# The second norm's reciprocal root kept in PSUM, and eight extra matmuls in each column chunk of a retention block

### Which function is being tuned?

```python
h = layer_norm(x, ln1_g, ln1_b)
q, k, v = split(h @ qkv_w + qkv_b, 3)
# per head; out_h along the image's columns, out_w along its rows
qk_h = einsum('bnhwc,bnHwc->bnhHw', q, k) * decay_h
qk_w = einsum('bnhwc,bnhWc->bnhwW', q, k) * decay_w
out  = (einsum(qk_h, v) + einsum(qk_w, v)) * 0.5
x = x + (out @ proj_w + proj_b) * gamma
h = layer_norm(x, ln2_g, ln2_b)
return x + gelu(h @ ffn_w1 + ffn_b1) @ ffn_w2 + ffn_b2
```

### What was edited?

The chain of the second norm gets a function of its own, `chain_second`. Variance plus epsilon (`var_eps2`) and the root (`root2`) now lie in columns 400 to 403 of PSUM bank 7, which the scores' 400 columns leave free; every operation of the chain has one operand there, and a copy to SBUF comes at the end. Because `scores` writes that bank, in the last stage it now waits for the chain of the strip before. `chain_first` stays as it was, with a semaphore of its own. In the column passes TensorE issues eight 128 x 128 matmuls of 112 columns between `scores` and the wait for `probs`; they go to the free columns of the chunk's output bank.

```diff
+    IDLE_WORK = 8
+        var_eps2, root2 = bank[7][:, CH:CH + T], bank[7][:, CH + T:CH + 2 * T]
...
-            def scores(b, i):
+            def scores(b, i, roots=0):
+                if roots:
+                    pe.wait_ge(shift2_done, roots)
...
             def values(b, i):
...
+                o = o_bank(i)
+                if FIRST_COL <= i < LAST_PASS:
+                    for n in range(IDLE_WORK):
+                        pe.matmul(o[:, CH:512], w_up[:, n % 2, 0, 0:P], w_up[:, 0, 1, 0:512 - CH],
+                                  start=True, stop=True, skip_group_check=True)
                 pe.wait_ge(probs_done, (chunk_no(b, i) + 1) * 2)
-                o = o_bank(i)
...
                 if s in C_SCORES:
-                    scores(b, C_SCORES[s])
+                    scores(b, C_SCORES[s], strip_no(b, s))
...
+            def chain_second(b, s):
+                n = strip_no(b, s)
+                mv, rstd, shift = mv2[:, s % 2], rstd2[:, s % 2], shift2[:, s % 2]
+                nh, t, y = neg_half[:, 0:T], newton[:, 0:T], root2
+                dve.wait_ge(mv2_done, (n + 1) * T)
+                dve.tensor_scalar(var_eps2, mv[:, :, 1], EPS, None, ALU.add).then_inc(chain2_step, 1)
+                dve.wait_ge(chain2_step, n * CHAIN2 + 1)
+                dve.tensor_scalar(y.bitcast(I32), var_eps2.bitcast(I32), -0.5, RSQRT_SEED,
+                                  ALU.mult, ALU.add).then_inc(chain2_step, 1)
+                dve.tensor_scalar(nh, var_eps2, -0.5, None, ALU.mult).then_inc(chain2_step, 1)
+                done = 3
+                for _ in range(NEWTON_STEPS):
+                    for step in (lambda: dve.tensor_tensor(t, y, nh, ALU.mult),
+                                 lambda: dve.tensor_tensor(t, y, t, ALU.mult),
+                                 lambda: dve.scalar_tensor_tensor(out=y, in0=t, scalar=1.5, in1=y,
+                                                                  op0=ALU.add, op1=ALU.mult)):
+                        dve.wait_ge(chain2_step, n * CHAIN2 + done)
+                        step().then_inc(chain2_step, 1)
+                        done += 1
+                dve.wait_ge(chain2_step, n * CHAIN2 + done)
+                dve.tensor_copy(rstd, y).then_inc(root_taken, 1)
+                dve.scalar_tensor_tensor(out=shift, in0=mv[:, :, 0], scalar=-1.0, in1=y,
+                                         op0=ALU.mult, op1=ALU.mult).then_inc(shift2_done, 1)
...
                 if in_image(s):
-                    chain(b * CHAINS_IMG + PAIRS1 + s, mv2[:, s % 2], rstd2[:, s % 2], shift2[:, s % 2], mv2_done,
-                          (strip_no(b, s) + 1) * T, T, shift2_done)
+                    chain_second(b, s)
```

More of the change, by code:

```diff
@@ L1 @@
+import math
 from contextlib import ExitStack
@@ L60, in build @@
     C_SLOTS = STRIPS + LAG_DOWN
-    CHAIN = 3 + 3 * NEWTON_STEPS
-    CHAINS_IMG = PAIRS1 + STRIPS
+    CHAIN1, CHAIN2 = 3 + 3 * NEWTON_STEPS, 3 + 3 * NEWTON_STEPS
     assert N % STRIP == 0 and CHUNKS % 2 == 0 and HD == 32 and STRIPS % 2 == 1
@@ L160, in build @@
         bn1_done, bn2_done, mv1_done, mv2_done = sem("bn1_done"), sem("bn2_done"), sem("mv1_done"), sem("mv2_done")
-        chain_step, shift1_done, shift2_done = sem("chain_step"), sem("shift1_done"), sem("shift2_done")
+        chain1_step, chain2_step = sem("chain1_step"), sem("chain2_step")
+        shift1_done, shift2_done, root_taken = sem("shift1_done"), sem("shift2_done"), sem("root_taken")
         norm1_done, norm2_done = sem("norm1_done"), sem("norm2_done")
@@ L748, in moments, with chain_first @@
                     dve.bn_aggr(mv[:, i], bn[:, i]).then_inc(mv_done, 1)
-            def chain(n, mv, rstd, shift, mv_done, seen, tiles, shift_done):
-                dve.wait_ge(mv_done, seen)
+            def chain_first(b, p):
+                n, tiles = b * PAIRS1 + p, len(pair_strips(p)) * T
+                mv, rstd, shift = mv1[:, p % 2], rstd1[:, p % 2], shift1[:, p % 2]
+                dve.wait_ge(mv1_done, tiles1(b, p))
                 var, ve, nh, t = mv[:, 0:tiles, 1], var_eps[:, 0:tiles], neg_half[:, 0:tiles], newton[:, 0:tiles]
                 y = rstd[:, 0:tiles]
-                dve.tensor_scalar(ve, var, EPS, None, ALU.add).then_inc(chain_step, 1)
-                dve.tensor_scalar(nh, var, EPS, -0.5, ALU.add, ALU.mult).then_inc(chain_step, 1)
-                dve.wait_ge(chain_step, n * CHAIN + 1)
+                dve.tensor_scalar(ve, var, EPS, None, ALU.add).then_inc(chain1_step, 1)
+                dve.tensor_scalar(nh, var, EPS, -0.5, ALU.add, ALU.mult).then_inc(chain1_step, 1)
+                dve.wait_ge(chain1_step, n * CHAIN1 + 1)
                 dve.tensor_scalar(y.bitcast(I32), ve.bitcast(I32), -0.5, RSQRT_SEED,
-                                  ALU.mult, ALU.add).then_inc(chain_step, 1)
+                                  ALU.mult, ALU.add).then_inc(chain1_step, 1)
                 done = 3
@@ L765, in chain @@
                                                                   op0=ALU.add, op1=ALU.mult)):
-                        dve.wait_ge(chain_step, n * CHAIN + done)
-                        step().then_inc(chain_step, 1)
+                        dve.wait_ge(chain1_step, n * CHAIN1 + done)
+                        step().then_inc(chain1_step, 1)
                         done += 1
-                dve.wait_ge(chain_step, n * CHAIN + done)
+                dve.wait_ge(chain1_step, n * CHAIN1 + done)
@@ L770, in chain @@
                 dve.scalar_tensor_tensor(out=shift[:, 0:tiles], in0=mv[:, 0:tiles, 0], scalar=-1.0, in1=y,
-                                         op0=ALU.mult, op1=ALU.mult).then_inc(shift_done, 1)
+                                         op0=ALU.mult, op1=ALU.mult).then_inc(shift1_done, 1)
+            def chain_second(b, s):
[21 more added lines that the diff above has]
+                                         op0=ALU.mult, op1=ALU.mult).then_inc(shift2_done, 1)
@@ L779, in moments_first @@
                         lambda i: ln1_buffer(strips[i // T])[:, i % T])
-            def chain_first(b, p):
-                chain(b * CHAINS_IMG + p, mv1[:, p % 2], rstd1[:, p % 2], shift1[:, p % 2], mv1_done,
-                      tiles1(b, p), len(pair_strips(p)) * T, shift1_done)
             def low_part(n, local):
```

### What did one profiled run look like?

The page is one execution under the profiler, slowest core; times in us unless marked ns, Lnnn a source line. Parts: engine busy times, 40 slices in busy tenths (PEclk is TensorE's granted clock), DMA queues, the critical chain, the costliest instruction groups (busy, mean ns, idle before and its releaser), DMA issues.

```text
span 4279.8 us, 142046 instructions
## 1 busy us (share of the span) xinstructions
PE 3926.9 (92%) x61812; PEld 3664.1 (86%) x61812; DVE 2980.3 (70%) x7399; ACT 2030.3 (47%) x4114; POOL 1813.8 (42%) x1462
## 2 busy tenths in 40 slices
PE   7999999889998999989999899998999989999898
PEld 6878888788887898878888789987889878898788
DVE  5558965688656886568855688556985568855687
ACT  4525554255542556425564255642556335563355
POOL 1226722266222672227622267222762226622366
PEclk9959999699985999969998699986999769997799
DMA  3321223212232122322222222322223222232221
GB/s 103 93 77 57 73 84 91 73 57 73 83 92 73 58 75 86 90 69 62 70 91 89 65 63 72 98 83 63 69 68 98 84 66 69 68 101 79 67 67 54
DMA packets 436588, 326.78 MB, mean 76 GB/s; under 512 B 24577, under 2 KB 435457, under 8 KB 435969
## 3 DMA queue, kind: packets, MB, share of 16 engines
q1 hardware_dynamic: 435968, 317.70, 24.6%
HBM read 212.75 MB, written 104.86 MB: 74 GB/s over the span
## 4 chain that ended last, share of the span: by engine, by line
PE 66%; DVE 24%; issue 5%; ACT 2%; DMA 2%; POOL 1%; SPq 0%; DVEq 0%; ACTq 0%
PE ps L472 31%; PE ps L487 14%; PE ps L500 10%; PE ps L564 8%; DVE newton L762 4%; DVE probs L798 4%; DVE rstd L764 4%; DVE newton L763 3%; PE ps L464 3%; DVE img L818 2%; DVE h_t L787 2%; DVE img L832 1%; DVE rstd L758 1%; DVE bn L744 1%; DMA v_chunk<-v_rows 1%
## 5 line engine op out<-in xcount | busy, mean ns | idle before, releaser
L798 DVE TENSOR_TENSOR probs<-ps,decay 80x800 f32<-80x800 f32 x1024 | 967.5, 977 | 436.7 <-PE ps L487 435.8
L472 PE MATMUL ps<-h_t,w_up 128*128 128x256 f32 x4800 | 665.7, 295 | 147.0 <-DVE h_t L787 109.0
L472 PEld LDWEIGHTS ps<-h_t,w_up 128*128 128x128 f32 x4800 | 624.0, 201 | 176.9 <-DVE h_t L787 125.5
L424 POOL TENSOR_TENSOR act_t<-img,act_t 128x512 fp32r<-128x512 f32 x400 | 515.7, 1289 | 544.3 <-ACT act_t L716 535.0
L487 PE MATMUL ps<-img 32*80 32x80 f32 x20480 | 692.5, 289 | 44.5 <-DVE probs L798 44.5
L487 PEld LDWEIGHTS ps<-img 32*80 32x80 f32 x20480 | 598.6, 190 | 138.8 <-DVE probs L798 63.6
L390 POOL TENSOR_TENSOR shared<-shared,v_bias 128x512 f32<-128x512 f32 x200 | 257.5, 1288 | 1035.7 <-ACT shared L669 1035.7
L472 PE MATMUL ps<-h_t,w_qkv 128*128 128x256 f32 x4800 | 656.3, 289 | 1.5 <-ACT shared L669 1.3
L564 PE MATMUL ps<-w_down,act_t 128*128 128x256 f32 x4800 | 626.7, 287 | 25.8 <-POOL act_t L424 19.3
L500 PE MATMUL ps<-probs,v_chunk 80*32 80x80 f32 x20480 | 614.6, 283 | 26.5 <-DMA v_chunk<-v_rows 22.7
L564 PEld LDWEIGHTS ps<-w_down,act_t 128*128 128x128 f32 x4800 | 586.3, 191 | 45.9 <-ACT img L712 22.7
(11 more groups left out here) (58 smaller groups left out, 4630.8 us busy)
## 6 DMA issues: line engine op xcount, KB each, us to landing
v_chunk<-v_rows SPq DMA_DIRECT2D x512, 200.0 KB, 2.7
img<-in_x SPq DMA_DIRECT2D x232, 256.0 KB, 3.0
v_rows<-shared SPq DMA_DIRECT2D x200, 256.0 KB, 2.5
out<-img SPq DMA_DIRECT2D x200, 256.0 KB, 2.2
shared<-in_x SPq DMA_DIRECT2D x168, 256.0 KB, 3.0
img<-in_L_conv_ffn_w SPq DMA_DIRECT2D x2, 512.0 KB, 7.8
img<-in_L_conv_qkv_w SPq DMA_DIRECT2D x1, 768.0 KB, 5.8
img<-in_L_conv_proj_w SPq DMA_DIRECT2D x1, 256.0 KB, 6.7
```

What stands on the lines that cost most here:

```text
L424: pool.tensor_tensor(act_t[:, 1, ks], act_f[:, ks], act_t[:, 0, ks].bitcast(F32), ALU.subtract).then_inc(act_lo[half], 1)
L472: last = pe.matmul(o, left(a, k), right(c, k), start=(i == 0), stop=(i == len(terms) - 1))
L798: dve.tensor_tensor(probs[:, i % 2, heads].rearrange("p e (l n) -> p e l n", l=LINES), pairs[pair_slot(i, j)][:, :, 0:CH].rearrange("p e ( ...
```

### How long did it take before?

| | |
|---|---|
| time, median of 3 runs | 4304.73 us (4291.76 to 4309.13) |
| the profiled execution: its time, its span | 4281.88 us, 4279.8 us |
| TensorE matmul busy | 3926.9 us, 92% |
| VectorE busy | 2980.3 us, 70% |
| ScalarE busy | 2030.3 us, 47% |
| GpSimd busy | 1813.8 us, 42% |
| mean granted TensorE clock | 0.89 |
| granted clock, column passes, 790 to 800 us and 810 to 820 us | 1.00 and 0.50 |

### What was expected?

The prediction took VectorE to pace the last stage, TensorE after the change, and TensorE to be nearly full in the column passes. It summed 4305 - 110 (last stage) + 25 (column passes) = 4220 us, between 4120 and 4400 us.

### Did it help?

Change in run time: +6.2%.

The changed kernel takes 4570.77 us (median of 4 runs, 4567.09 to 4572.63), the kernel before 4303.34 us (4291.76 to 4309.13). The ratio is 1.062, 95% interval 1.060 to 1.063: slower by 267 us, where a gain of 85 us was forecast (110 us less 25 us).

What follows compares the result with a forecast made beforehand.

Steps and rivals of the forecast that it cites:

- The chain: Last stage: with a PSUM operand in every operation, the second norm's chain falls from 4 to 7 us to about 2.7 us.
- The term: Last stage: 110 us back from TensorE's idle time and from the slow clock at the stage's start.
- The scores' wait: Last stage: the scores' new wait for the second norm's chain should seldom bind; no size was given.
- The extra matmuls' own time: Column passes: eight products of 112 columns take 0.45 to 0.8 us, estimated from twelve of 256 columns in 1.60 us.
- The clock: Column passes: if the extra matmuls hold 2.4 GHz, a chunk takes 3.1 us against 3.0 us, about 25 us lost.
- The strongest way to the other side: Column passes: clock stays at 1.2 GHz, each chunk grows about 1 us, 250 us in all, 4445 us; slower: chance 0.26.
- the premise of holding: Column passes: the extra matmuls hold TensorE's clock at 2.4 GHz, so that a chunk takes 3.1 us.

Runs made afterwards that it cites:

- run 57: Not a follow-up run: "run" is a verb here; the kernel before ran 57 column-pass chunks at the high clock, in 2.78 us instead of 3.10 us.

### Why was the prediction wrong?

**The main cause.** The eight extra matmuls cost TensorE 1.88 us in each of 256 column chunks, 481 us in all, where the forecast had 25 us. Two things make up that price: float32r matmuls of 112 columns take about as long as those of 256, and the column passes ran at 1.2 GHz throughout. With the extra matmuls alone the kernel went from 4291 to 4771 us (+480 us). The other part of the change gained: with the chain alone it took 4078 us (-213 us). The two act in different stages, and their sum, +267 us, is what the change measured.

**The chain: mechanism right, size too small.** The prediction said that operations between SBUF tiles wait for GpSimd, that a PSUM operand ends that, and that the chain falls to 2.7 us; it measured 2.43 us, without a stalled operation in any of the 200 chains, though about half of their operations ran beside a GpSimd operation. With the same chain and its tiles back in SBUF the stalls, most of them of 1.1 to 1.25 us, returned and the kernel took 4416 us, so the operand's place is the cause. The row that the prediction read as a PSUM operand beside GpSimd work (0.68 us, at 973.24 us) was no evidence for it: in that trace GpSimd is idle from 972.70 to 974.31 us. The Trainium skill, page "SBUF — State Buffer", section "SBUF: two separate sides", says that VectorE and GpSimd share a port pair under an exclusive lock, which a VectorE operation wants in a two-port mode or, against a GpSimd operation that reads SBUF, with two SBUF inputs. The trace agrees: beside GpSimd work 1.22 us between SBUF tiles, 0.16 us with a PSUM operand. The term was 110 us and the last stage gave 204 us. I had counted little more than the idle time before the up products; that fell by 128 us (147.0 to 19.2 us). Those products themselves became 44 us shorter too (665.7 to 622.1 us for the same 4800). Part of that is the clock: by the granted clock of the two traces the eight last stages spent 173 us at 1.2 GHz before and 104 us after. The rest, some 32 us, is spread over the projection's waits, down products and values, and is not split further.

**The scores' wait: right.** The prediction expected it to bind seldom; TensorE waited 2.5 us for the chain in the whole changed kernel. That holds only because the chain is short: with the tiles in SBUF the same wait cost 168.5 us.

**The extra matmuls' own time: the step that failed first.** The prediction scaled 256-column products (1.60 us for twelve) down by columns and got 0.45 to 0.8 us for eight of 112. Eight measured 1.04 us at 2.4 GHz and 1.88 us at 1.2 GHz. The trace of the kernel before could have warned, with up products of 256 columns at 1.2 GHz:

```profile
860.19 5.24 PE L472 MATMUL ps<-h_t,w_up 128*128 128x256 f32 x24 [4.08 <-DVE h_t L787]
```

That is about 0.22 us each, and an extra matmul of 112 columns takes 0.235 us, no less. With 56 columns eight still took 1.83 us; in bfloat16, with 112 columns, 0.86 us. So at these widths a float32r matmul costs nearly the same whatever its columns.

**The clock: the step that decided.** The prediction took as the likeliest case that the extra matmuls, as dense work, hold the clock at 2.4 GHz. It did not ask at which level the passes begin, nor whether these matmuls can raise it. In the second image of the changed kernel TensorE waits there 3.19 us for v and 2.01 us for the first products; the values between the two waits still take 0.90 us, those behind both 1.56 us:

```profile
762.05 0.90 PE L513 MATMUL ps<-probs,v_chunk 80*32 80x80 f32 x40 [3.19 <-DMA v_chunk<-v_rows]
...
765.84 1.68 PE L496 MATMUL ps<-img 32*80 32x80 f32 x40 [2.01 <-DVE probs L834]
767.45 1.56 PE L513 MATMUL ps<-probs,v_chunk 80*32 80x80 f32 x40
```

The matmuls of the change never raised the clock again: the values took 1.56 us in all 256 chunks with extra matmuls, and the passes 179 to 181 us in every image. Twenty-four a chunk did not raise it either. The kernel before, without any, drops to the low level there too, but in its passes the granted clock rose in every image, once or twice and for 7 to 14 us, before it fell back (1.00 at 790 to 800 us, 0.50 at 810 to 820 us). With the float32r matmuls these rises were gone. Holding is another matter. Where the clock had risen while the first three chunks had bfloat16 matmuls, the change's own matmuls ran at 2.4 GHz in all 29 chunks behind them, at 3.45 us a chunk instead of 4.99 us; where it had not risen, it stayed low for all 29. So the premise of holding was right, and the premise of being there was wrong.

**The strongest way to the other side.** It was named (the clock stays at 1.2 GHz) and is what happened, but priced at 1 us a chunk, 250 us, where the passes lost 494 us: 1.88 us a chunk for the matmuls, and some 13 us besides. The kernel before had run 57 of the passes' chunks at the high clock, in 2.78 us instead of 3.10 us, which is of that size (57 x 0.32 = 18 us). The stated range, up to 4400 us, left out the 4445 us that the prediction itself gave this case. Even the high clock would not have paid with float32r: the column passes took about 129 us an image then, against 119 us without extra matmuls.

### What carries over to other kernels?

Where small VectorE operations stand beside long GpSimd ones, one PSUM operand in each can take them out of GpSimd's way; price it by what the next stage waits for and also by the clock that those waits cost. Before matmuls are added to hold a clock, look at which level the stage is entered, and price them at that level from a matmul of the same type, not by their columns. Time a change's parts one by one: here -213 us and +480 us stood under one number.

### What did the runs show of the hardware that was not expected?

- A float32r matmul with 128 x 128 weights took 0.229 us with 56 columns and 0.235 us with 112 at 1.2 GHz, and 0.13 us with 112 columns at 2.4 GHz; in bfloat16 0.108 and 0.062 us (all as an eighth of a group of eight). The Trainium skill, page "TensorE: Matmul & The Clock Gate", section "LDWEIGHTS (loading the stationary operand)", puts a weight load at its columns divided by 1.2, in ns. That is 107 ns for 128 columns, as an estimate from the page. The bfloat16 matmuls at 1.2 GHz followed one another at about that distance (0.108 us); the float32r ones took over twice as much, and at 2.4 GHz the bfloat16 ones took less. No run here separates the weight load from the matmul, so which of the two makes float32r dear stays open.
- TensorE was busy in the records for all of 20 us at a granted clock of 0.50, stretch after stretch. A full busy time in the records is no sign that the clock will rise. While bfloat16 matmuls ran it rose: in all eight images where eight chunks had them, in six of eight where three chunks had them. Whether they raised it, or only left room for the rises that the passes show without any extra matmul, no run separates; nor is it known why the float32r ones went without a rise.
- The column passes' scores take 1.66 to 1.69 us at either clock, while the row chunks' scores take 0.96 us at 2.4 GHz. Both have the same shape; the column passes read their tokens with a stride. That the stride is the cause was not tried.
